# Gated cross-attention and FFN on one core: x2 of four chunks turned through HBM and VectorE, and three orders changed

## The chip, the cores and the metric

One Trainium2 chip, one of its cores. The metric is the device time of one execution in microseconds. The engines are TensorE (PE: matmuls and the transposes done by matmul), VectorE (DVE), ScalarE (ACT), GpSimd (POOL) and SyncE (SP), which here issues nearly all DMA transfers in one queue, in program order. TensorE has its operands in SBUF and writes PSUM. The engines run side by side, each through its own instructions in order, and meet at semaphores.

## What is computed

x and ctx are (4, 512, 512) in fp32; layernorm has no weights; 16 heads of 32; the softmax of a token runs over its own 16 x 16 scores (head against head), not over other tokens.

```python
Q = layernorm(x) @ Wq.T + bq; K = ctx @ Wk.T + bk; V = ctx @ Wv.T + bv      # each (b, s, 16, 32)
weight = softmax(einsum('bshd,bsgd->bshg', Q, K))
attn = einsum('bshg,bsgd->bshd', weight, V)
x2 = x + tanh(g_xattn) * (attn @ Wo.T + bo)
out = x2 + tanh(g_ffn) * (layernorm(x2) @ (weight_f * scale[:, None]).T + bias_f)
```

## The kernel before

The 2048 tokens are eight chunks of 256 (two tiles of 128 rows), and the program is a pipeline of steps 0 to 8, on every engine a function of the step i. Steps 2 to 5 are the same (a hardware loop on most engines). In such a step TensorE does, in this order: the scores of chunk i, the O layer of chunk i-1, the K and Q layers of chunk i+1, the weighted sum of V of chunk i (`attend`), eight transposes of the normalized x2 of chunk i-1 (`turn_x2`), the V layer of chunk i+1, and the F (FFN) layer of chunk i-1.

A layer's operands are split into a high part (fp32r, made by ACT) and a low part (the rest, made by DVE, for ctx by POOL), and a product is the sum of three: high by high, high by low, low by high. A left operand has to stand with its columns on the partitions. For x1 (the normalized x) of chunks 3 to 7 that is done without TensorE: DVE writes x1 in an order of 32-wide blocks (`x1_apply`), SP saves it to HBM (`save_x`) and loads it back in quads of partitions (`load_x_quads`), and one 32x32-block transpose on DVE (`x1_turn`) writes it to the second half of `raw_spare`. For x2 (normalized by `second_stats`, the root on POOL, and `second_apply`, into `v_or_norm`) the transposes are TensorE's, into the PSUM banks `turn_ps`; ACT (`x2_high`) and DVE (`turned_lo` with `x2_parts`) read them from there. `v_or_norm` also holds the V rows between `v_bias` and `save_v`.

The orders around the change, of step i:

- DVE: `scores_turn(i)`, `softmax_a(i)`, `x1_turn(i+1)`, `o_residual(i-1,0)`, `softmax_b(i)` with `o_residual(i-1,1)` behind it, the low parts of x1 of chunk i+1, `spread_first(i)`, stats and apply of x2 tile by tile, `norm_stats` and `x1_apply` of chunk i+2, the low parts of x2, `v_bias` twice, `attn_low(i,0)`, `attn_low(i,1)`, `f_residual` twice.
- ACT: `exp`, `x1_high(i+1)`, `k_bias`, `q_bias`, `attn_copy(i,0)`, `x2_high(i-1)`, `attn_high(i,0)`, `lay_keys(i+1)`, `attn_copy(i,1)`, `attn_high(i,1)`, `ctx_high(i+2)`.
- SP: `load_res(i)`, `load_ctx(i+2)`, `save_k`, `save_q`, `load_k`, `load_q` (all of i+1), `save_x(i+2)`, `save_v(i+1)`, `load_x_quads(i+2)`, `save_y(i-1)`, `load_v(i+1)`, `load_x(i+3)`.
- POOL: `spread_last(i)`, the two roots of x2, the root of x1, `x2_bias`, `res_bias`, `ctx_low(i+2)`.

`q_layer(i+1)` waits for the low parts of x1 of both tiles; `ctx_high(i+2)` waits for the load of ctx and for the end of `v_layer(i+1)`, since there is one `ctx_parts`; `k_layer(i+2)`, in the next step, waits for `ctx_low(i+2)`; `save_q` waits for both of `q_bias`. Step 6 has no F layer and begins with the K and Q layers of chunk 7.

## Time and profile before

| | us |
|---|---|
| median of 3 runs (282.07 to 284.26) | 283.91 |
| the profiled execution, whole | 282.85 |
| its span, first to last instruction | 281.1 |
| mean granted TensorE clock, share of full | 0.988 |

The span is what the profile shows; 1.75 us of the profiled execution lie outside it. In the timelines a start is in us from the span's start, and the brackets tell how long the engine stood idle before and what ended that. Step 4 runs from the score at 152.69 to the one at 184.57. A line such as L496 or L913 is a helper's and serves many tiles.

### The profile page before, as it was taken

Reading aid. Unit: us, or ns where it says so; the run is one execution under the profiler, and the core shown is the slowest. Engines: PE = TensorE matmul, PEld = TensorE weight load, DVE = VectorE, ACT = ScalarE, POOL = GpSimd, SP = SyncE. Lnnn points to the kernel's source line nnn. Section 1 sums busy time; section 2 is a strip of 40 time slices with the busy share of each in tenths; the row PEclk is TensorE's granted clock in tenths of the full one; section 3 lists DMA queues with packets and bytes.
Section 4 is the critical chain, followed back from the end, with each engine's and each line's share of the span. In section 5 each row is a group of like instructions: output and inputs, shape, how many; then the busy total and the mean of one; then the engine's idle time right before and its main releaser. Section 6 shows DMA issues by size and latency. Waiting matters only on the chain.

```text
span 281.1 us, 8653 instructions
## 1 busy us (share of the span) xinstructions
PE 267.5 (95%) x3516; PEld 236.4 (84%) x3516; DVE 197.6 (70%) x331; ACT 144.4 (51%) x276; POOL 88.4 (31%) x80
## 2 busy tenths in 40 slices
PE   7899998598999999999999999999999899999995
PEld 7789987497988898879988899889988798887775
DVE  2694459269886977479774987479774845598874
ACT  4656543854596236742387226932388332944700
POOL 4104000032158116232182125332181231802722
PEclk9999999779999999999999999999999999999999
DMA  6996769875787764767486863877387618263202
GB/s 220 338 386 215 235 217 231 253 195 115 251 263 221 166 225 148 234 175 195 148 246 206 217 221 123 238 206 186 147 231 219 153 77 234 70 126 78 100 37 112
DMA packets 71912, 53.83 MB, mean 191 GB/s; under 512 B 36688, under 2 KB 59984, under 8 KB 71888
## 3 DMA queue, kind: packets, MB, share of 16 engines
q1 hardware_dynamic: 71744, 52.97, 64.3%
q8 instruction: 17, 0.28, 0.5%
q10 hardware_dynamic: 144, 0.52, 0.5%
q14 instruction: 7, 0.06, 0.1%
HBM read 34.08 MB, written 19.40 MB: 190 GB/s over the span
## 4 chain that ended last, share of the span: by engine, by line
PE 63%; DMA 8%; SPq 7%; issue 7%; ACT 6%; POOL 4%; DVE 3%; DVEq 0%; POOLq 0%; ACTq 0%
PE acc L496 51%; PE score_ps L496 4%; ACT late L796 3%; PE score_ps L616 3%; DMA late<-wv_t 3%; PE attn_ps L638 3%; PE turn_ps L530 2%; SPq L350 2%; DMA k_rows<-k_scratch 2%; DMA v_scratch<-v_or_norm 2%; DMA q_pad<-q_scratch 1%; SPq L374 1%; SPq L335 1%; POOL late L1259 1%; POOL x_res L1253 1%
## 5 line engine op out<-in xcount | busy, mean ns | idle before, releaser
L496 PE MATMUL acc<-ctx_parts,wk_parts 128*128 128x256 f32 x384 | 49.7, 288 | 1.9 <-POOL ctx_parts L1247 1.4
L496 PEld LDWEIGHTS acc<-ctx_parts,wk_parts 128*128 128x128 f32 x384 | 48.1, 195 | 3.3 <-POOL ctx_parts L1247 1.6
L796 ACT ACTIVATE late<-attn_ps 32x256 f32<-32x256 f32 x124 | 46.5, 375 | 6.1 <-PE attn_ps L638 3.2
L1242 POOL TENSOR_TENSOR rstd<-var_eps,minus_half 128x1 f32<-128x1 f32 (+1 forms) x24 | 17.5, 728 | 96.1 <-DVE var_eps L937 96.1
L496 PE MATMUL acc<-wv_parts,ctx_parts 128*128 128x512 f32 x192 | 46.0, 394 | 0.8 <-ACT wv_parts L720 0.8
L496 PEld LDWEIGHTS acc<-wv_parts,ctx_parts 128*128 128x128 f32 x192 | 35.4, 188 | 8.2 <-issue 1.0
L496 PE MATMUL acc<-wo_parts,xa_parts 128*128 128x512 f32 x168 | 40.3, 394 | 0.7 <-ACT xa_parts L720 0.5
L496 PE MATMUL acc<-xa_parts,wq_parts 128*128 128x256 f32 x336 | 40.9, 280 | 0.0
L496 PEld LDWEIGHTS acc<-xa_parts,wq_parts 128*128 128x128 f32 x336 | 40.2, 188 | 0.3
L496 PEld LDWEIGHTS acc<-wo_parts,xa_parts 128*128 128x128 f32 x168 | 31.0, 188 | 8.0 <-ACT xa_parts L720 1.0
L496 PE MATMUL acc<-wf_parts,x_parts 128*128 128x512 f32 (+1 forms) x132 | 29.6, 379 | 0.0
L770 ACT ACTIVATE q_t<-acc,bq_col 128x256 f32<-128x256 f32 x32 | 13.4, 470 | 28.6 <-PE acc L496 28.5
L496 PEld LDWEIGHTS acc<-wf_parts,x_parts 128*128 128x128 f32 x132 | 24.0, 188 | 4.9 <-issue 0.2
L1253 POOL TENSOR_TENSOR x_res<-x_res,bo_row 128x512 f32<-128x512 f32 x16 | 22.5, 1425 | 17.0 <-DVE bf_row L1123 16.1
L1247 POOL TENSOR_TENSOR ctx_parts<-ctx_raw,ctx_parts 128x1024 fp32r<-128x1024 f32 x6 | 14.5, 2424 | 35.8 <-ACT ctx_parts L720 35.8
L913 DVE TENSOR_TENSOR xa_parts<-late,xa_parts 128x512 fp32r<-128x512 f32 x14 | 11.1, 790 | 20.6 <-ACT xa_parts L720 20.6
L770 ACT ACTIVATE k_t<-acc,bk_col 128x256 f32<-128x256 f32 x32 | 13.4, 470 | 22.0 <-PE acc L496 21.9
L784 ACT ACTIVATE k_keys<-k_rows 128x1024 f32<-128x1024 f32 x8 | 16.5, 2065 | 11.4 <-DMA k_rows<-k_scratch 11.4
L1266 POOL TENSOR_TENSOR spread<-probs_t,same_token 128x768 f32<-128x768 f32 x6 | 10.1, 1685 | 32.8 <-DVE probs_t L1032 32.8
L1259 POOL TENSOR_TENSOR late<-late,bf_row 128x512 f32<-128x512 f32 x14 | 18.6, 1343 | 4.5 <-DVE x_parts L913 3.4
L1002 DVE STREAM_TRANSPOSE turned<-score_ps 128x512 f32<-128x512 f32 x16 | 10.5, 694 | 12.4 <-PE score_ps L616 12.2
L751 ACT ACTIVATE probs<-probs 128x512 f32<-128x512 f32 x8 | 5.1, 632 | 24.8 <-DVE probs L1017 24.8
(89 smaller groups left out, 372.5 us busy)
## 6 DMA issues: line engine op xcount, KB each, us to landing
ctx_raw<-ctx_t SPq DMA_DIRECT2D x8, 512.0 KB, 4.4
x_norm<-x SPq DMA_DIRECT2D x8, 512.0 KB, 5.3
k_scratch<-k_t SPq DMA_DIRECT2D x8, 512.0 KB, 2.7
k_rows<-k_scratch SPq DMA_DIRECT2D x32, 128.0 KB, 3.2
q_pad<-q_scratch SPq DMA_DIRECT2D x32, 128.0 KB, 3.1
v_scratch<-v_or_norm SPq DMA_DIRECT2D x32, 128.0 KB, 2.1
v_keys<-v_scratch SPq DMA_DIRECT2D x16, 256.0 KB, 4.4
x_res<-x SPq DMA_DIRECT2D x8, 512.0 KB, 3.8
```

Of the source, the lines that this page charges most:

```text
L496: last = pe.matmul(dst, left(a, k), right(b, k), start=(n == 0), stop=(n == len(terms) - 1))
L616: last = pe.matmul(score_ps[r][HD * pair:HD * (pair + 1), ROWS * o:ROWS * (o + 1)], k_keys[half, n:n + 2].rearrange("p s g -> p (s g)"), q ...
L770: nc.scalar.activation(dst[:, :, m, :], acc[m // 2][:, TOK * (m % 2):TOK * (m % 2 + 1)].rearrange("p (t n) -> p t n", t=GROUPS), ACT.Ident ...
L784: nc.scalar.activation(k_keys[:].rearrange("p n (m q) -> p n m q", q=QH), k_rows[:].rearrange("p q m n -> p n m q"), ACT.Identity).then_in ...
L796: nc.scalar.activation(attn_rows(t, q), attn_block(t, q), ACT.Identity).then_inc(a_out, 1)
L913: return nc.vector.tensor_tensor(dst, src, hi.bitcast(F32), ALU.subtract)
L1002: nc.vector.transpose(by_half[:, b].rearrange("p e (s x) -> p e s x", s=2), score_ps[b][:].rearrange("p (e x s) -> p e s x", x=HT, s=2)).t ...
L1242: nc.gpsimd.tensor_tensor(rstd[which][:, t], var_eps[which][:, t], minus_half[:, t], ALU.pow).then_inc(n_rstd[which], count)
L1247: nc.gpsimd.tensor_tensor(ctx_parts[:, LO], ctx_raw[:], ctx_parts[:, HI].bitcast(F32), ALU.subtract).then_inc(ctx_lo, 1)
L1253: nc.gpsimd.tensor_tensor(x_res[:, t, :], x_res[:, t, :], bo_row[:], ALU.add).then_inc(res_biased, 1)
L1259: nc.gpsimd.tensor_tensor(x2_of(c)[:, t, :], x2_of(c)[:, t, :], bf_row[:], ALU.add).then_inc(x2_biased, 1)
L1266: nc.gpsimd.tensor_tensor(spread[:, first:].rearrange("p o h t -> p (o h) t"), probs_t[:, first:].rearrange("p o h -> p (o h)").unsqueeze( ...
```

## The change

For chunks 1 to 4, that is in steps 2 to 5, x2 takes x1's way. TensorE's eight transposes go. `second_apply` writes `v_or_norm` in the block order; SP saves it to a new HBM scratch (`save_x2`) and loads it back in four transfers (`load_x2_quads`); `x2_turn` on DVE transposes it into the half of `raw_spare` that x1 uses earlier in the step, and ACT and DVE make the high and low parts from there. DVE gets a step of its own for this (`bounced_step`), in which stats and apply of x2 come ahead of the low parts of x1 and of `softmax_b`. On SP `save_x2` is put first, `load_x2_quads` behind `load_res`, and `load_ctx` from ahead of `save_k` to behind `load_q`. POOL takes the roots of x2 ahead of `spread_last`. In all the repeated steps ACT takes `ctx_high(i+2)` ahead of `attn_copy(i,1)`, and DVE the two `f_residual` ahead of `attn_low(i,1)`. In the last two steps the second low part of x2 of chunk 6 and an F residual go behind the O residual of chunk 7.

```diff
+FIRST_BOUNCED_2 = 1
...
+        x2_quads = v_or_norm[:].rearrange("p t n -> p (t n)")
-        x1_t = raw_spare[:, TILES * D:].rearrange("p (k n) -> p k n", k=KC)
+        x_t = raw_spare[:, TILES * D:].rearrange("p (k n) -> p k n", k=KC)
...
+        def x2_by_pe(c):
+            return isinstance(c, int) and not FIRST_BOUNCED_2 <= c < CHUNKS - 3
+        def x2_source(c):
+            return turned_by_pe if x2_by_pe(c) else lambda t: x_t[:, :, P * t:P * (t + 1)]
...
+            def save_x2(c):
+                sp.wait_ge(n_done[1], TILES * (c + 1))
+                sp.sem_inc(sp_passed, 1)
+                sp.dma_start(x2_scratch.rearrange("(t p) n -> p t n", p=P), x2_norm[:]).then_inc(x2_saved, DMA)
+            def load_x2_quads(c):
+                sp.wait_ge(x2_saved, DMA * (c + 1 - FIRST_BOUNCED_2))
+                sp.sem_inc(sp_passed, 1)
+                for q in range(QH):
+                    sp.dma_start(x2_quads[HD * q:HD * (q + 1)].rearrange("p (a x) -> p a x", x=P),
+                                 x2_scratch.rearrange("(a s) (q x) -> q s a x", s=HD, q=QH)[q]
+                                 ).then_inc(x2_moved, DMA)
...
+                if not x2_by_pe(i - 1):
+                    save_x2(i - 1)
                 if exists(i) and not late_f(i - 1):
                     load_res(i)
+                if not x2_by_pe(i - 1):
+                    load_x2_quads(i - 1)
                 if late_f(i - 2):
                     save_y(i - 2, (1,))
-                if exists(i + 2):
+                if exists(i + 2) and x2_by_pe(i - 1):
                     load_ctx(i + 2)
                 if exists(i + 1):
                     save_k(i + 1)
                     save_q(i + 1)
                     load_k(i + 1)
                     load_q(i + 1)
+                if not x2_by_pe(i - 1):
+                    load_ctx(i + 2)
...
                 if exists(i - 1):
-                    turn_x2(i - 1, x1_read(i + 1) if first(i - 1) else x2_read(i - 2))
+                    if x2_by_pe(i - 1):
+                        turn_x2(i - 1, x1_read(i + 1) if first(i - 1) else x2_read(i - 2))
                     v_layer(i + 1)
...
                 lay_keys(i + 1)
+                if exists(i + 2):
+                    ctx_high(i + 2)
                 attn_copy(i, 1)
                 attn_high(i, 1)
-                if exists(i + 2):
-                    ctx_high(i + 2)
...
+            def x2_turn(c):
+                dve.wait_ge(x2_moved, DMA * QH * (c + 1 - FIRST_BOUNCED_2))
+                nc.vector.transpose(x_t.rearrange("p k (a s) -> p a k s", s=HD),
+                                    x2_quads.rearrange("p (a k r) -> p a k r", k=KC, r=HD)
+                                    ).then_inc(x2_turned, TILES)
...
+                if not x2_by_pe(c):
+                    dve.wait_ge(n_rstd[1], TILES * c + t + 1)
+                    nc.vector.tensor_scalar(
+                        x2_norm[:, t, :].rearrange("p (q k r) -> p k q r", q=QH, k=KC),
+                        x2_of(c)[:, t, :].rearrange("p (k q r) -> p k q r", k=KC, q=QH), moments[1][:, t, 0:1],
+                        rstd[1][:, t:t + 1], ALU.subtract, ALU.mult).then_inc(n_done[1], 1)
+                    return
...
+            def bounced_step(i):
+                scores_turn(i)
+                softmax_a(i)
+                o_residual(i - 1, 0)
+                second_stats(i - 1, 0)
+                x1_turn(i + 1)
+                o_residual(i - 1, 1)
+                second_stats(i - 1, 1)
+                second_apply(i - 1, 0)
+                second_apply(i - 1, 1)
+                turned_lo(xa_parts, x1_hi, x1_lo, i + 1, src=x1_source(i + 1))
+                softmax_b(i)
+                spread_first(i)
+                norm_stats(0, x_norm, i + 2)
+                x1_apply(i + 2)
+                x2_turn(i - 1)
+                v_bias(i + 1, 0)
+                turned_lo(x2_parts, x2_hi, x2_lo, i - 1, src=x2_source(i - 1))
+                v_bias(i + 1, 1)
+                attn_low(i, 0)
+                f_residual(i - 1, 0)
+                f_residual(i - 1, 1)
+                attn_low(i, 1)
...
             def last_softmax_step(i):
...
                 attn_low(i, 1)
-                turned_lo(x2_parts, x2_hi, x2_lo, i - 1, (1,))
-                f_residual(i - 1, 0)
             def last_step(i):
                 o_residual(i - 1, 0)
+                turned_lo(x2_parts, x2_hi, x2_lo, i - 2, (1,))
                 second_stats(i - 1, 0)
+                f_residual(i - 2, 0)
...
             def pool_step(i):
+                if not x2_by_pe(i - 1):
+                    root(1, i - 1, 0, 1)
+                    root(1, i - 1, 1, 1)
                 if exists(i) and not shared_spread(i):
                     spread_last(i)
-                if exists(i - 1):
+                if exists(i - 1) and x2_by_pe(i - 1):
                     root(1, i - 1, 0, 1)
                     root(1, i - 1, 1, 1)
```

## Rows read from the trace of the kernel before

**Rows 1.** The page, part 1: span and busy time of each engine.
```profile
span 281.1 us, 8653 instructions
PE 267.5 (95%) x3516; PEld 236.4 (84%) x3516; DVE 197.6 (70%) x331; ACT 144.4 (51%) x276; POOL 88.4 (31%) x80
```

**Rows 2.** Windows, score to score: stretch, length, busy us PE, PEld, DVE, ACT, POOL.
```profile
152.69:184.57 31.88, 31.88 (x434) 28.36 (x433) 23.97 (x41) 16.68 (x34) 11.07 (x9) 1.00 0.68 198
...
120.60:152.69 32.09, 31.89 (x434) 28.36 (x433) 24.31 (x41) 17.48 (x35) 11.04 (x9) 1.00 0.67 196
88.51:120.60 32.09, 31.93 (x434) 28.35 (x433) 23.24 (x39) 15.61 (x33) 11.06 (x9) 1.00 0.70 203
```

**Rows 3.** Timeline of PE, step 4: start us, length us, engine, line, operation, count.
```profile
152.69 1.59 PE L616 MATMUL score_ps<-q_pad,k_keys 64*32 64x64 f32 x128
...
165.45 5.79 PE L496 MATMUL acc<-xa_parts,wq_parts 128*128 128x256 f32 x48
171.17 1.51 PE L638 MATMUL attn_ps<-spread,v_keys 64*32 64x64 f32 x128
172.61 1.09 PE L530 MATMUL turn_ps<-ident,v_or_norm 128*128 128x128 f32 x8
173.46 5.74 PE L496 MATMUL acc<-wv_parts,ctx_parts 128*128 128x512 f32 x24
```

**Rows 4.** Timeline of DVE, step 4.
```profile
154.29 1.31 DVE L1002 STREAM_TRANSPOSE turned<-score_ps 128x512 f32<-128x512 f32 x2 [0.23 <-PE score_ps L616]
...
156.97 1.24 DVE L958 STREAM_TRANSPOSE raw_spare<-raw_spare 128x1024 f32<-128x1024 f32 x1
...
172.98 2.93 DVE L950 TENSOR_SCALAR raw_spare<-x_norm,moments,rstd 128x512 f32<-128x512 f32 x2 [0.88 <-POOL rstd L1242]
...
183.71 0.69 DVE L913 TENSOR_TENSOR xa_parts<-late,xa_parts 128x512 fp32r<-128x512 f32 x1 [3.18 <-ACT xa_parts L720]
```

**Rows 5.** Timeline of DVE, step 1.
```profile
67.54 0.74 DVE L1079 SCALAR_TENSOR_TENSOR late<-acc,tanh_g,x_res 128x512 f32<-128x512 f32 x1
...
69.47 0.75 DVE L1079 SCALAR_TENSOR_TENSOR late<-acc,tanh_g,x_res 128x512 f32<-128x512 f32 x1
...
71.41 0.55 DVE L965 TENSOR_SCALAR v_or_norm<-late,moments,rstd 128x512 f32<-128x512 f32 x1
72.40 0.55 DVE L965 TENSOR_SCALAR v_or_norm<-late,moments,rstd 128x512 f32<-128x512 f32 x1 [0.45 <-POOL rstd L1242]
...
78.81 1.00 DVE L950 TENSOR_SCALAR raw_spare<-x_norm,moments,rstd 128x512 f32<-128x512 f32 x2 [0.59 <-POOL rstd L1242]
```

**Rows 6.** Timeline of ACT, step 4.
```profile
177.72 2.08 ACT L784 ACTIVATE k_keys<-k_rows 128x1024 f32<-128x1024 f32 x1 [0.22 <-DMA k_rows<-k_scratch]
179.82 3.19 ACT L796 ACTIVATE late<-attn_ps 32x256 f32<-32x256 f32 x8
...
183.58 1.04 ACT L720 ACTIVATE ctx_parts<-ctx_raw 128x1024 fp32r<-128x1024 f32 x1
```

**Rows 7.** Timeline of SP's queue, step 4: start and length of the issues.
```profile
172.21 0.34 SPq L328 DMA_DIRECT2D q_scratch<-q_t  x1
...
177.27 0.38 SPq L357 DMA_DIRECT2D x_scratch<-raw_spare  x1
```

**Rows 8.** DMA view: issues by line, count, KB each, median us to landing.
```profile
ctx_raw<-ctx_t SPq DMA_DIRECT2D x8, 512.0 KB, 4.4
...
k_scratch<-k_t SPq DMA_DIRECT2D x8, 512.0 KB, 2.7
...
x_scratch<-raw_spare SPq DMA_DIRECT2D x5, 512.0 KB, 3.8
raw_spare<-x_scratch SPq DMA_DIRECT2D x20, 128.0 KB, 2.5
```

**Rows 9.** Timeline of PE, step 6: the K layer of chunk 7.
```profile
219.42 5.91 PE L496 MATMUL acc<-ctx_parts,wk_parts 128*128 128x256 f32 x48 [1.41 <-POOL ctx_parts L1247]
```

**Rows 10.** Timeline of DVE, step 6: low parts of the last x1.
```profile
222.66 1.29 DVE L913 TENSOR_TENSOR last_x_parts<-raw_spare,last_x_parts 128x512 fp32r<-128x512 f32 x2 [0.70 <-ACT last_x_parts L720]
```

More of the change, by code:

```diff
@@ L152, in gated_attention_kernel @@
         x_saved, x_moved = sem("x_saved"), sem("x_moved")
+        x2_saved, x2_moved = sem("x2_saved"), sem("x2_moved")
         y_saved = [sem(f"y_saved{t}") for t in range(TILES)]
@@ L186, in gated_attention_kernel @@
         k_scratch = nc.dram_tensor("k_scratch", (P, KC * TOK), F32, kind="Internal").ap()
+        x2_scratch = nc.dram_tensor("x2_scratch", (TOK, D), F32, kind="Internal").ap()
         x_scratch = nc.dram_tensor("x_scratch", (TOK, D), F32, kind="Internal").ap()
@@ L266, in x1_source @@
         def x1_source(c):
-            return turned_by_pe if by_pe(c) else lambda t: x1_t[:, :, P * t:P * (t + 1)]
+            return turned_by_pe if by_pe(c) else lambda t: x_t[:, :, P * t:P * (t + 1)]
+        def x2_by_pe(c):
+            return isinstance(c, int) and not FIRST_BOUNCED_2 <= c < CHUNKS - 3
+        def x2_source(c):
+            return turned_by_pe if x2_by_pe(c) else lambda t: x_t[:, :, P * t:P * (t + 1)]
         def at_parts(c):
@@ L741, in free @@
                     reached(act, f_mm, TILES * (c - 1) + t + 1 if isinstance(c, int) and c > 0 else TILES * c)
-                turned_hi(x2_parts, x2_turned, x2_hi, c, free, tiles)
+                turned_hi(x2_parts, x2_turned, x2_hi, c, free, tiles, x2_source(c))
             def ctx_high(c):
@@ L957, in x1_turn @@
                 dve.wait_ge(x_moved, DMA * QH * (c + 1 - FIRST_BOUNCED))
-                nc.vector.transpose(x1_t.rearrange("p k (a s) -> p a k s", s=HD),
+                nc.vector.transpose(x_t.rearrange("p k (a s) -> p a k s", s=HD),
                                     x_quads.rearrange("p (a k r) -> p a k r", k=KC, r=HD)
                                     ).then_inc(x1_turned, TILES)
+            def x2_turn(c):
+                dve.wait_ge(x2_moved, DMA * QH * (c + 1 - FIRST_BOUNCED_2))
+                nc.vector.transpose(x_t.rearrange("p k (a s) -> p a k s", s=HD),
+                                    x2_quads.rearrange("p (a k r) -> p a k r", k=KC, r=HD)
+                                    ).then_inc(x2_turned, TILES)
             def norm_apply(which, src, dst, c, tiles=(0, 1)):
@@ L1143, in second_step @@
                 attn_low(1, 0)
-                attn_low(1, 1)
                 f_residual(0, 0)
                 f_residual(0, 1)
+                attn_low(1, 1)
             def next_to_last_step(i):
@@ L1167, in vector_step @@
                     return first_step()
+                if not x2_by_pe(i - 1):
+                    return bounced_step(i)
                 if late_f(i - 1):
@@ L1193, in vector_step @@
                 attn_low(i, 0)
-                attn_low(i, 1)
                 f_residual(i - 1, 0)
                 f_residual(i - 1, 1)
+                attn_low(i, 1)
             def last_softmax_step(i):
@@ L1294, in pool_step @@
             def pool_step(i):
+                if not x2_by_pe(i - 1):
+                    root(1, i - 1, 0, 1)
+                    root(1, i - 1, 1, 1)
                 if exists(i) and not shared_spread(i):
                     spread_last(i)
-                if exists(i - 1):
+                if exists(i - 1) and x2_by_pe(i - 1):
                     root(1, i - 1, 0, 1)
```

## Prediction, made before the result was known

> **What bounds the kernel now.** I read the page first, then the windows from score to score, then the timelines of one repeated step engine by engine. The page shows TensorE busy 95% of the span [rows 1]. The windows sharpen it: step 4 lasts 31.88 us and TensorE is busy for all of it; steps 2 and 3 last 32.09 us, with some 0.2 us of gaps [rows 2]. VectorE is busy for 23 to 24 us of a step, ScalarE for 16 to 17, GpSimd for 11. So in the steps that the change touches only less work on TensorE can help, and only as long as everything else still comes in time. What has to come in time is read from the timelines: the Q layer needs x1's low parts 12.76 us after the score began (152.69 to 165.45), and the next score comes 19.12 us after the Q layer began [rows 2, 3].
>
> **The transposes (PE).** `turn_x2` starts 0.85 us ahead of the V layer, 172.61 to 173.46 [rows 3]. Without it V follows `attend` directly, so a step on TensorE alone is 31.03 us. Four steps give 3.4 us, and that is nearly the whole prize.
>
> **VectorE, up to the Q layer.** In the new step nine instructions or groups stand between the start of `scores_turn` (call it D) and the last low part of x1. From `scores_turn` to the place where `x1_turn` stood are 2.68 us (154.29 to 156.97 [rows 4]); there the O residual now starts. An O residual with its stats up to the next instruction takes 1.93 (67.54 to 69.47), `x1_turn` 1.24, the second residual with stats 1.94 (69.47 to 71.41), from the first apply to the second 0.99, the second apply 0.55 [rows 4, 5], the two low parts 1.29 [rows 10]: 10.6 us together, 10.5 if neighbours overlap as they do in the rows. The apply now writes in blocks. Its bounds are `x1_apply`, which writes in the same order: two took 1.00 us with GpSimd silent (step 1 [rows 5]), and 2.93 while GpSimd was adding biases (step 4 [rows 4]). I take the 0.5 each, because nothing is left in GpSimd's queue at that time but the roots that this stretch itself feeds. With D where it was, 1.60 after the score (154.29), x1 would be ready at 12.1 to 12.2, and the cover up to 12.76 would be 0.6 us. D may thus come up to 0.6 us later for nothing; every us beyond holds TensorE for as long.
>
> **What makes D later.** `attn_low(i,1)` now stands last in VectorE's step, with `scores_turn` behind it, and waits for `attn_high(i,1)`, which on ScalarE now stands behind `ctx_high(i+2)`, which waits for the load of ctx. That load is now issued behind `load_q`. Count from Q, the start of the Q layer (165.45). `save_q` went at Q+6.76, and the first issue behind `load_q`, which was x1's save, at Q+11.82 [rows 7]; nothing in the change moves these as long as `save_k` is through by then (second rival). So `load_ctx` goes at Q+11.82. Landing: x1's save took 3.8 us, counted over its five issues at this very place, and ctx 4.4 as a median of its own places [rows 8]; I take 3.9, nearest to the row with the same queue ahead of it: Q+15.7. ScalarE would have been free with `lay_keys` at Q+14.35 (177.72 and 2.08 [rows 6]), so it now stands for 1.4 us. Then `ctx_high` 1.04; from the copies' start to the start of `attn_low` 3.89 (179.82 to 183.71); `attn_low` 0.69 [rows 4, 6]: VectorE is free at Q+21.3. The next score comes at Q+18.27 (19.12 less 0.85), so D is 3.0 us after the score and not 1.6. x1 is ready at 13.5 to 13.7, the Q layer at 12.76: TensorE waits some 0.8 us in every step that follows such a step. The loop closes on itself (Q sets `load_ctx`, that sets D, that sets the next Q), so the wait repeats and does not grow.
>
> **x2's own way.** The second apply ends at D+9.3. The save lands some 3 us later (3.8 at most by its row); four loads take 1.9 us to issue by the rate of x1's, and land 2.5 after the last began [rows 8]: about D+17. `x2_turn` stands behind `softmax_b`, `spread_first`, `norm_stats` and `x1_apply`, which end at about D+20 as I add them up. So the round trip costs nothing; its cover is 3 us. `x2_turn` itself (1.24 by its twin) is done at about D+21.2. ScalarE takes x2's high parts behind the first copies, and TensorE wants them with the F layer, which begins one layer of 5.7 us (V's 5.74 [rows 3]) ahead of the next score, at Q+12.6 or D+23.2: cover over 1 us. The four `x2_turn`, 5 us of VectorE, thus cost nothing: an engine with 8 us idle in a step does them behind the deadline of x1. The low parts of x2 now come from SBUF instead of PSUM; the F layer wants them 1.9 us later still. The F residuals ahead of `attn_low(i,1)`, and the reorder of the last two steps, I cost at nothing: each moves an instruction under 1 us whose reader is TensorE work further on.
>
> The Trainium skill speaks against the exchange: "VectorE: DVE Perf Modes", Rules for kernel authors, sends a 128x128 transpose to TensorE if PSUM can take the result. By that rule a step would lose the difference of the two prices, 1.24 less 0.85 or 0.4 us, 1.6 in all; no run here compares the two. The rows above speak otherwise only because the two engines are not equally busy.
>
> **Step 6.** TensorE waits 1.41 us there for ctx's low part [rows 9]. `ctx_high` moves from 183.58 (Q+18.1 [rows 6]) to Q+15.7, 2.4 us earlier, or 1.6 earlier against a score that itself comes 0.85 earlier: the wait goes. But the Q layer of chunk 7 comes directly behind, at 1.6 (score) and 5.7 (K layer, as long as Q's 5.72 [rows 3]), 7.3 us after the score, and its x1 is ready at D+2.68, and 1.24 for the turn, 0.5 for the first high part (half of ctx's 1.04), 1.29 for the low parts and 0.1 between [rows 4, 6, 10]: 8.9 us. Before, Q began at 1.6+1.41+5.7 = 8.7. What is late next is thus x1, and the step loses 0.2.
>
> **The sum.** Step 2: 32.09 to 31.03, 1.06 less (in step 1 the load of ctx stands where it stood, so D is early). Step 3: 32.09 to 31.83, 0.26. Steps 4 and 5: 0.05 each. Step 6: 0.2 more. Together 1.2 us of the profiled execution's 282.85, giving 281.6; the median of the runs is 283.91, which would give 282.7. I forecast half-way, 282.2.
>
> **Rivals.**
>
> *ctx in time.* If the load lands by Q+14.9 or VectorE's chain is 0.8 shorter, TensorE never waits: 3.2 us more over steps 3 to 6. Gain 4.4, time 279.0. For it: ctx's 512 KB may follow the loads faster than a save. Against: the queue ahead of it is full with 1 MB of K and Q.
>
> *Slower: `save_k` behind x2's loads on SP.* The save of x2 goes at D+9.3, the four loads at about D+12.4 to D+14.3, `save_k` then, and its 2.7 us [rows 8] end at about D+17.2. `load_k` wants to go when `save_q` is issued, at Q+7.1 (172.21 and 0.34 [rows 7]), that is D+17.7. The margin is 0.5 us. If x2's save takes the 3.8 of its row, or the loads of x, x_res and V still hold the DMA engines, `load_k`, `load_q` and `load_ctx` slide, and with them D and the next Q, one for one. From 1.0 us of slide (a round trip 1.5 us longer than I add up) steps 3 to 6 cost 4 us more than forecast and the kernel is slower by 2.8, about 1%; at 2 us it takes 290. For it: 1 MB more per step in a queue with 68% busy DMA engines [rows 2]. Against: the DMA engines' load there is an average, and the Q save ahead falls in a quiet stretch.
>
> *The transposes gone, everything else hidden differently:* the applies meet GpSimd's work after all and cost 1.5 each [rows 4]. x1 is then 1.9 later, as is every Q from step 2 on; the time is 290. Against: GpSimd's queue, above.
>
> **Chances.** About 1% is what a measurement of this kernel can tell from no change. My forecast, with its own range of 280.5 to 284.5: 0.45. ctx in time, wholly or by half (from 0.4 us less wait per step it is over 1%): 0.30. `save_k` or a slower transfer: 0.20, of which about half is beyond 1%. The applies: 0.05. So faster by over 1% 0.30, within 1% 0.50, slower 0.20. The range for eight in ten reaches from the first rival to a slide of 1 us: 278.6 to 286.8.
>
> **What would show it.** Right: no `turn_ps` from `v_or_norm` in steps 2 to 5; ScalarE idle ahead of `ctx_high` until the load of ctx; `attn_low(i,1)` directly ahead of `scores_turn`, which starts some 3 us after the score; a gap of 0.8 us on TensorE ahead of the Q layer in steps 3 to 5, ended by x1's low part; steps of 31.0, 31.8, 31.8, 31.8. Wrong: a gap ahead of the F layer (then x2's way is the bound); VectorE idle at `x2_turn`; applies of 1.5 us; `load_k` waiting for `k_saved`; Q layers without a gap.

## The result and the profile after

| | before | after |
|---|---|---|
| median of 10 runs each, side by side, us | 282.28 (281.08 to 284.54) | 288.98 (287.34 to 292.57) |
| the profiled execution, whole, us | 282.85 | 291.15 |
| its span, us | 281.1 | 289.4 |

The ratio of after to before is 1.0225, with a 95% interval of 1.018 to 1.0271. The kernel became slower by 6 to 7 us; I had forecast 282.2, and no change within 1% as the likeliest verdict. The profiled execution of after lies 2.2 us above its median, so that the losses read from it below, 8.3 us in all, stand for 6.7 between the medians, and the profiles of the second, the fourth and the ninth experiment lie 2 to 4 us above theirs, so that single steps are read from these and not spans.

The page of after, part 1, answers to [rows 1], and the first line of its part 4 gives the shares of the chain that ended last:

```profile
span 289.4 us, 8617 instructions
PE 268.3 (93%) x3484; PEld 235.7 (81%) x3484; DVE 203.1 (70%) x335; ACT 145.3 (50%) x276; POOL 93.0 (32%) x80
...
PE 38%; DMA 20%; ACT 12%; SPq 10%; issue 9%; DVE 8%; POOL 4%; DVEq 0%; POOLq 0%; ACTq 0%
```

TensorE issues 32 instructions fewer (3516 before) and is busy 0.8 us longer, in a span that grew by 8.3. The transposes went, and idle time came in their place. Only 38% of the last chain is TensorE (63% before), and 20% are transfers (8% before).

Windows of after from score to score, with [rows 2] to compare: stretch, length, busy us of PE, PEld, DVE, ACT, POOL, granted clock, DMA share, GB/s. The five lines are steps 2 to 6.

```profile
87.95:120.15 32.20, 30.98 (x426) 27.60 (x425) 25.02 (x40) 13.82 (x26) 11.84 (x10) 1.00 0.77 225
120.15:153.44 33.29, 31.91 (x426) 27.67 (x425) 24.94 (x40) 16.06 (x32) 11.99 (x9) 1.00 0.76 219
153.44:187.12 33.68, 31.93 (x426) 27.63 (x425) 24.90 (x40) 16.63 (x34) 12.33 (x9) 1.00 0.74 213
187.12:220.84 33.72, 31.98 (x425) 27.61 (x424) 24.90 (x40) 16.69 (x34) 12.31 (x9) 1.00 0.75 219
220.84:252.55 31.71, 28.23 (x409) 25.39 (x408) 16.81 (x27) 15.68 (x34) 11.09 (x8) 0.95 0.52 141
```

Before, the five were 32.09, 32.09, 31.88, 31.86 and 27.85. The differences, 0.11, 1.20, 1.80, 1.86 and 3.86, are 8.83 us, less 0.56 by which the first score came earlier: the 8.3 of the span. From the last score to the end both kernels take 36.8 us. So nothing is lost in the tail, the loss of the repeated steps grows from the first to the third and stays, and step 6 loses most.

The timeline of TensorE in step 4 of after, beside [rows 3]: start, length, instruction, and in brackets the idle time ahead of it and what ended that.

```profile
153.44 1.59 PE L646 MATMUL score_ps<-q_pad,k_keys 64*32 64x64 f32 x128
154.96 5.80 PE L526 MATMUL acc<-wo_parts,xa_parts 128*128 128x512 f32 x24
161.87 6.18 PE L526 MATMUL acc<-ctx_parts,wk_parts 128*128 128x256 f32 x48 [1.11 <-DVE late L1124]
168.68 5.96 PE L526 MATMUL acc<-xa_parts,wq_parts 128*128 128x256 f32 x48 [0.64 <-ACT k_t L801]
174.57 1.51 PE L668 MATMUL attn_ps<-spread,v_keys 64*32 64x64 f32 x128
176.01 5.74 PE L526 MATMUL acc<-wv_parts,ctx_parts 128*128 128x512 f32 x24
```

V now follows the weighted sum of V directly, and no gap stands ahead of the F layer either. The two gaps, 1.75 us together, stand ahead of K and Q. K's is ended by the O residual (L1124), whose reading frees the PSUM bank; it is late because VectorE begins late. Q's bracket names ScalarE's bias of K, but the first half of the Q layer needs only the first two of those four, and they end at 166.38; the other thing it waits for are x1's low parts, which end at 168.54 (the line at 167.26 below). VectorE, in the same step, beside [rows 4]:

```profile
157.66 0.69 DVE L944 TENSOR_TENSOR xa_parts<-late,xa_parts 128x512 fp32r<-128x512 f32 x1 [3.29 <-ACT xa_parts L751]
158.30 1.31 DVE L1047 STREAM_TRANSPOSE turned<-score_ps 128x512 f32<-128x512 f32 x2
...
166.15 1.19 DVE L1015 TENSOR_SCALAR v_or_norm<-late,moments,rstd 128x512 f32<-128x512 f32 x2
167.26 1.28 DVE L944 TENSOR_TENSOR xa_parts<-raw_spare,xa_parts 128x512 fp32r<-128x512 f32 x2
...
178.12 1.23 DVE L996 STREAM_TRANSPOSE raw_spare<-v_or_norm 128x1024 f32<-128x1024 f32 x1
```

VectorE is idle for 3.29 us, makes `attn_low(3,1)`, and only then begins `scores_turn`, 4.86 us after the score instead of 1.60. ScalarE, which it waits for, stands for the load of ctx (beside [rows 6]):

```profile
181.29 2.09 ACT L815 ACTIVATE k_keys<-k_rows 128x1024 f32<-128x1024 f32 x1 [0.23 <-DMA k_rows<-k_scratch]
186.34 1.09 ACT L751 ACTIVATE ctx_parts<-ctx_raw 128x1024 fp32r<-128x1024 f32 x1 [2.96 <-DMA ctx_raw<-ctx_t]
```

The chain of waits, in order of time (start, length, what), goes round the loop once in every step. From the Q save of step 4 to the K layer of step 5, behind which the Q layer begins at 202.41:

```profile
175.62 2.94 DMA q_scratch<-q_t
...
180.71 5.61 DMA ctx_raw<-ctx_t
186.34 1.09 ACT ctx_parts L751
...
190.72 0.64 ACT xa_parts L751
...
194.79 0.67 DVE late L1124
195.60 6.19 PE acc L526 x48
```

That Q layer sets the next Q save and with it the next load of ctx. TensorE is one link of this loop, the queue of SyncE and a transfer the others. SyncE's issues in step 4, beside [rows 7]:

```profile
172.59 0.34 SPq L354 DMA_DIRECT2D k_scratch<-k_t  x1
175.62 0.34 SPq L339 DMA_DIRECT2D q_scratch<-q_t  x1
176.17 2.09 SPq L361 DMA_DIRECT2D k_rows<-k_scratch  x4
178.71 1.73 SPq L346 DMA_DIRECT2D q_pad<-q_scratch  x4
180.71 0.41 SPq L332 DMA_DIRECT2D ctx_raw<-ctx_t  x1
```

and the landings by line, beside [rows 8] (count, KB each, median us from issue to landing):

```profile
ctx_raw<-ctx_t SPq DMA_DIRECT2D x8, 512.0 KB, 5.6
...
k_scratch<-k_t SPq DMA_DIRECT2D x8, 512.0 KB, 4.5
...
x_scratch<-v_or_norm SPq DMA_DIRECT2D x4, 512.0 KB, 3.0
v_or_norm<-x_scratch SPq DMA_DIRECT2D x16, 128.0 KB, 2.6
```

(The last two are x2's; the view gives its scratch the name of x1's.) Step 6, beside [rows 9], and the granted clock in the first part of its Q layer:

```profile
223.70 5.91 PE L526 MATMUL acc<-ctx_parts,wk_parts 128*128 128x256 f32 x48 [1.27 <-POOL ctx_parts L1319]
231.82 7.38 PE L526 MATMUL acc<-last_x_parts,wq_parts 128*128 128x256 f32 x48 [2.21 <-ACT k_t L801]
...
231.82:237.00 5.18, 5.18 (x31) 5.18 (x32) 3.64 (x5) 1.08 (x4) 2.77 (x1) 0.67 0.27 104
```

K still waits for ctx's low part, Q waits 2.21 us more, and the Q layer itself takes 7.38 us instead of 5.76, at a granted clock of 0.67 for its first 5.18 us, which is between the two levels of 2.4 and 1.2 GHz.

### The profile page after: what moved, and what is told of

The parts are those of the page before. It is cut to its first block, busy times and chain, and to the rows that moved or that the text cites. A ratio compares the mean times of both kernels' runs of the same rounds, so it can differ in the third digit from the quotient of the medians.

```text
span 289.4 us, 8617 instructions
## 1 busy us (share of the span) xinstructions
PE 268.3 (93%) x3484; PEld 235.7 (81%) x3484; DVE 203.1 (70%) x335; ACT 145.3 (50%) x276; POOL 93.0 (32%) x80
## 4 chain that ended last, share of the span: by engine, by line
PE 38%; DMA 20%; ACT 12%; SPq 10%; issue 9%; DVE 8%; POOL 4%; DVEq 0%; POOLq 0%; ACTq 0%
PE acc L526 30%; DMA ctx_raw<-ctx_t 8%; ACT late L827 6%; DMA q_scratch<-q_t 4%; PE score_ps L526 4%; SPq L346 3%; DMA late<-wv_t 3%; SPq L361 2%; DMA q_pad<-q_scratch 2%; DMA k_scratch<-k_t 2%; ACT ctx_parts L751 1%; ACT k_t L801 1%; DMA v_scratch<-v_or_norm 1%; SPq L398 1%; DVE turned L1047 1%
## 5 line engine op out<-in xcount | busy, mean ns | idle before, releaser
L1338 POOL TENSOR_TENSOR spread<-probs_t,same_token 128x768 f32<-128x768 f32 x6 | 15.0, 2498 | 30.0 <-DVE probs_t L1077 30.0
L944 DVE TENSOR_TENSOR xa_parts<-late,xa_parts 128x512 fp32r<-128x512 f32 x14 | 12.4, 884 | 16.0 <-ACT xa_parts L751 16.0
L1116 DVE SCALAR_TENSOR_TENSOR late<-acc,tanh_g,late 128x512 f32<-128x512 f32 (+1 forms) x11 | 8.0, 726 | 17.0 <-PE acc L526 17.0
L1047 DVE STREAM_TRANSPOSE turned<-score_ps 128x512 f32<-128x512 f32 x16 | 10.5, 693 | 11.6 <-PE score_ps L646 11.4
```

What stands on the lines that cost most here:

```text
L944: return nc.vector.tensor_tensor(dst, src, hi.bitcast(F32), ALU.subtract)
L1047: nc.vector.transpose(by_half[:, b].rearrange("p e (s x) -> p e s x", s=2), score_ps[b][:].rearrange("p (e x s) -> p e s x", x=HT, s=2)).t ...
L1338: nc.gpsimd.tensor_tensor(spread[:, first:].rearrange("p o h t -> p (o h) t"), probs_t[:, first:].rearrange("p o h -> p (o h)").unsqueeze( ...
```

## The experiments

Two theories stood at first. *Theory 1*: the load of ctx, moved behind `load_q`, lands so late that ScalarE, `attn_low(i,1)` and `scores_turn` slide, and the loop above closes at more than TensorE's 31 us. *Theory 2*, my slower rival: x2's transfers stand ahead of `save_k` on SyncE and delay K's way. The ratios are against the kernel before, run on the same chip beside each.

### The load of ctx back ahead of `save_k`

```diff
-                if exists(i + 2) and x2_by_pe(i - 1):
+                if exists(i + 2):
                     load_ctx(i + 2)
...
                     load_q(i + 1)
-                if not x2_by_pe(i - 1):
-                    load_ctx(i + 2)
```

> The changed kernel with the load of ctx alone put back ahead of the save of K (behind the loads of x2). Theory 1, the loop through the late load of ctx (load of ctx behind load_q, landing 5.6 us later, ctx_high, second copies, attn_low, scores_turn, x1, Q layer): ctx lands before lay_keys ends, scores_turn starts about 2 us after the score instead of 4.9, TensorE no longer waits ahead of the K and Q layers, steps 3 to 5 take 31.0 to 31.3 us instead of 33.3 to 33.7, and the time is 278 to 280. Theory 2, x2's round trip and its traffic are to blame (save_k behind them on SP, K landing late): the save of K and the load of ctx now share the DMA engines, K's rows come 1 to 2 us late, steps stay at 32 to 33.7 us and the time at 283 to 289.

Measured: 288.53 us, ratio 1.0199 (1.012 to 1.0278); steps of 32.15, 33.40, 32.49, 32.19 and 30.50. ScalarE no longer waits for ctx in the repeated steps, and yet hardly anything is won. It now waits for the rows of K:

```profile
181.57 2.06 ACT L813 ACTIVATE k_keys<-k_rows 128x1024 f32<-128x1024 f32 x1 [1.80 <-DMA k_rows<-k_scratch]
```

On SyncE the load of ctx goes at 171.37, the save of K at 172.04, behind x2's four loads; that save now lands in 5.5 us as a median (2.7 before), and SyncE waits for it 14.9 us in seven times:

```profile
SPq L358 <- DMA k_scratch<-k_t: 14.9, 7, 2.9
```

Theory 1 alone falls: one late transfer has been exchanged for another on the same loop.

### ctx's high parts back behind the second copies

```diff
                 lay_keys(i + 1)
-                if exists(i + 2):
-                    ctx_high(i + 2)
                 attn_copy(i, 1)
                 attn_high(i, 1)
+                if exists(i + 2):
+                    ctx_high(i + 2)
```

> The changed kernel with ctx_high alone put back behind attn_high(i,1) on ScalarE; the load of ctx stays late. Theory 1: what made scores_turn late was that the second copies stood behind ctx_high, so scores_turn is back at about 1.6 us after the score, steps 2 to 5 take 31.0 us; ctx's low part then ends some 4 us after the next score, which the repeated steps cover (K layer 7.1 us after the score) and step 6 does not: K of chunk 7 waits 2 to 2.5 us there. Time 279 to 281. Theory 2 (x2's round trip): steps stay above 32 us and the time above 284.

Measured: 285.62 us, ratio 1.0047 (1.0001 to 1.0094). Most of the loss is gone with `ctx_high` out of VectorE's way, as theory 1 has it; `scores_turn` of step 4 stands 1.62 us after the score again. What keeps it from a gain is seen where steps 1 and 2 meet. In VectorE's timeline and in GpSimd's:

```profile
89.58 2.71 DVE L944 TENSOR_TENSOR xa_parts<-late,xa_parts 128x512 fp32r<-128x512 f32 x1
...
89.31 2.44 POOL L1319 TENSOR_TENSOR ctx_parts<-ctx_raw,ctx_parts 128x1024 fp32r<-128x1024 f32 x1 [1.40 <-ACT ctx_parts L751]
```

`attn_low`, which takes 0.69 alone, started inside GpSimd's low part of ctx and ended 0.54 after it. In step 6 K waits 2.66 us for that low part. So `ctx_high` put last gives up the long loop for a collision with GpSimd and a late K layer of chunk 7.

### The orders alone, x2 still turned by TensorE

The kernel before, with the load of ctx behind `load_q` in steps 2 to 5, `ctx_high` ahead of the second copies, and `attn_low(i,1)` last.

```diff
-                if exists(i + 2):
+                if exists(i + 2) and first(i - 1):
                     load_ctx(i + 2)
...
                     load_q(i + 1)
+                if exists(i + 2) and not first(i - 1):
+                    load_ctx(i + 2)
...
                 lay_keys(i + 1)
+                if exists(i + 2):
+                    ctx_high(i + 2)
                 attn_copy(i, 1)
                 attn_high(i, 1)
-                if exists(i + 2):
-                    ctx_high(i + 2)
...
                 attn_low(i, 0)
-                attn_low(i, 1)
                 f_residual(i - 1, 0)
                 f_residual(i - 1, 1)
+                attn_low(i, 1)
```

> The kernel before, x2 still turned by TensorE, with the three orders of the change alone in the repeated steps: load of ctx behind load_q (steps 2 to 5), ctx_high ahead of the second copies, attn_low(i,1) behind the F residuals. Theory 1: scores_turn starts 4 us after the score, x1 comes some 9.8 us later, TensorE waits about 1.3 us in steps 3 to 5 and step 6 loses 1.4: time 286 to 288 against 282.3 before. Theory 2 (x2's round trip is to blame): no change, 282 to 283.

Measured: 293.81 us, ratio 1.0334 (1.0232 to 1.0435): slower than the whole change, without any of x2's transfers. In step 4:

```profile
165.12 6.08 PE L498 MATMUL acc<-ctx_parts,wk_parts 128*128 128x256 f32 x48 [1.61 <-DVE late L1081]
...
188.99 1.06 ACT L722 ACTIVATE ctx_parts<-ctx_raw 128x1024 fp32r<-128x1024 f32 x1 [3.40 <-DMA ctx_raw<-ctx_t]
```

The loop is the same: ScalarE waits 3.40 for ctx, `scores_turn` (160.43) comes 4.17 after the score (156.26), and K waits 1.61 for the O residual. I had expected too little here, because I had counted only Q's wait for x1. K's wait for the O residual comes first: here VectorE does the first residual behind `x1_turn`, 3.83 us after it began `scores_turn` (164.26 less 160.43), where the change has it 2.68 after (160.98 less 158.30). Theory 2 alone falls.

### The save of x1 later

In the changed kernel the save of x1 goes 0.6 us behind the load of ctx. Here it goes behind the save of V.

```diff
-                if exists(i + 2):
-                    save_x(i + 2)
                 if exists(i + 1):
                     save_v(i + 1)
+                if exists(i + 2):
+                    save_x(i + 2)
```

> The changed kernel with x1's save (save_x) put behind the save of V on SP, so that nothing follows the load of ctx in the queue for some 2 us. Theory A, the load of ctx lands at 5.6 us and not at 3.9 because x1's save, issued 0.6 us behind it, shares the DMA engines with it: ctx lands 4.0 us after its issue, D is 1.6 us earlier, steps 3 to 5 take 32 us, time 282 to 284. Theory B, it lands late because of the K and Q loads ahead of it or because reading ctx is itself slow: 5.4 to 5.8 us as before, time 288 to 290.

Measured: 289.5 us, ratio 1.02 (1.0118 to 1.0283). In the profile ctx still lands in 5.3 us as a median, 4.6 in step 4, and ScalarE still waits 1.7 to 2.1 for it in steps 3 to 5. Steps 4 and 5 are 1.0 to 1.3 us shorter than in the changed kernel, but step 2 is 2.8 us longer (35.03), with the first O residual waiting 2.72 us for the save of an output, and the median is no better. Sharing with the save of x1 directly behind is thus a part of the long landing, and not the whole of it.

### The load of ctx at the head of the step

There, behind the load of x and ahead of `save_x2`, SyncE merely waits for the applies of x2, in step 4 of the changed kernel from 160.9 to 167.4.

```diff
                 if not x2_by_pe(i - 1):
+                    load_ctx(i + 2)
                     save_x2(i - 1)
...
                     load_q(i + 1)
-                if not x2_by_pe(i - 1):
-                    load_ctx(i + 2)
```

> The changed kernel with the load of ctx alone moved, to the head of SP's step ahead of save_x2. Theory 1 alone (what costs time is that ctx lands late): ctx lands some 12 us after the score, long before ScalarE is at ctx_high; scores_turn starts 2 us after the score, steps 3 to 5 take 31.0 to 31.5 us, time 278 to 280. Theory 1 with theory 2 beside it (the save and loads of x2 delay the save of K and so K's rows, as in the run with the load of ctx ahead of save_k): K's rows still come 1 to 2 us late, scores_turn stays at 3 us or more, steps 32 to 32.5 us, time 282 to 284.

Measured: 279.21 us, ratio 0.9871 (0.9798 to 0.9945): faster than both kernels. The windows of steps 2 to 6:

```profile
88.03:119.38 31.35, 30.94 (x426) 27.60 (x425) 25.34 (x40) 15.79 (x32) 13.86 (x10) 1.00 0.80 233
119.38:150.49 31.11, 31.11 (x426) 27.61 (x425) 24.95 (x40) 16.57 (x34) 12.26 (x9) 1.00 0.86 244
150.49:181.49 31.00, 31.00 (x426) 27.54 (x425) 24.84 (x40) 16.70 (x34) 12.25 (x9) 1.00 0.84 236
181.49:212.49 31.00, 31.00 (x426) 27.54 (x425) 24.86 (x40) 16.44 (x34) 12.25 (x9) 1.00 0.84 237
212.49:239.74 27.25, 26.74 (x410) 23.95 (x409) 16.80 (x27) 12.64 (x27) 8.49 (x7) 1.00 0.54 147
```

Steps 4 and 5 are 31.00 us with TensorE busy for all of it. SyncE issues the load 6 us after the score, where the changed kernel did so 27 us after it (153.44 to 180.71), and ScalarE takes `ctx_high` with no wait:

```profile
156.53 0.40 SPq L332 DMA_DIRECT2D ctx_raw<-ctx_t  x1
161.58 0.37 SPq L382 DMA_DIRECT2D x_scratch<-v_or_norm  x1
...
177.64 1.04 ACT L750 ACTIVATE ctx_parts<-ctx_raw 128x1024 fp32r<-128x1024 f32 x1
```

One moved DMA separates this kernel from the changed one. Its landing is hardly shorter there (5.1 us as a median over all eight loads, 5.6 in the changed kernel), but nobody waits for it. Theory 1 holds in this form: the load cost time behind Q's loads and beside K's save, and none that is seen at the head of the step.

### The same, and the load of the residual's x behind `load_q`

```diff
-                if exists(i) and not late_f(i - 1):
+                if exists(i) and not late_f(i - 1) and x2_by_pe(i - 1):
                     load_res(i)
...
-                if late_f(i - 1):
+                if late_f(i - 1) or not x2_by_pe(i - 1):
                     load_res(i)
```

> The kernel of the run e6 with the load of x for the residual also moved, from between the save and the loads of x2 to behind load_q, so that only x2's own transfers stand ahead of the save of K. Theory 1 with theory 2: K's save lands about 1 us earlier than in e6, K's rows are in time, steps 31.0 to 31.3 us, 277.5 to 279.5; that is 1 to 4 us less than e6. Theory 1 alone: no difference to e6, both 278 to 280. The load moved may itself be late for the O residual of the next step (which has 10 us); I expect not.

Measured: 285.05 us, ratio 1.0021 (0.9975 to 1.0068), not the gain that I expected. K's save did land faster (3.5 us, 4.2 in the experiment above), but GpSimd now waits some 8 us for the load ahead of the bias of x_res, with the low part of ctx queued behind it, and in step 6 K waits for that:

```profile
214.27 2.58 POOL L1324 TENSOR_TENSOR x_res<-x_res,bo_row 128x512 f32<-128x512 f32 x2 [8.62 <-DMA x_res<-x]
216.81 2.80 POOL L1318 TENSOR_TENSOR ctx_parts<-ctx_raw,ctx_parts 128x1024 fp32r<-128x1024 f32 x1
...
219.66 7.44 PE L525 MATMUL acc<-ctx_parts,wk_parts 128*128 128x256 f32 x48 [3.21 <-POOL ctx_parts L1318]
```

It is the pattern of the change once more: a load put late in SyncE's queue, and behind its reader, on the reader's engine, an operation of another chunk that TensorE wants.

### Both orders of ctx put back

The load ahead of `save_k` as in the first experiment, and `ctx_high` last as in the second.

```diff
-                if exists(i + 2) and x2_by_pe(i - 1):
+                if exists(i + 2):
                     load_ctx(i + 2)
...
-                if not x2_by_pe(i - 1):
-                    load_ctx(i + 2)
...
-                if exists(i + 2):
-                    ctx_high(i + 2)
                 attn_copy(i, 1)
                 attn_high(i, 1)
+                if exists(i + 2):
+                    ctx_high(i + 2)
```

> The changed kernel with both orders of ctx put back: the load ahead of save_k and ctx_high last on ScalarE. Theory: the second copies wait only for lay_keys, so scores_turn is at 2 us; but ctx's low part on GpSimd now begins when attn_low(i,1), which the change put behind the F residuals, is due on VectorE, and holds it up to 2.5 us where it comes first (as in steps 1 and 2 of the run with ctx_high last); and K of chunk 7 waits 2.5 to 3.5 us in step 6. Time 282 to 285. If the orders of ctx were the whole of the loss: 278 to 280.

Measured: 289.49 us, ratio 1.025 (1.018 to 1.0321), more than expected. The rows of K are late for ScalarE (19.7 us over seven waits, 11.4 over seven before), and in step 6 K waits 3.63 us for the low part of ctx. So the loss of the first experiment doesn't go with `ctx_high` out of the way; it sits in K's rows.

### x2's transfers taken out of the first experiment

`save_x2` and `load_x2_quads` are gone and `x2_turn` waits for the second apply instead, so x2 isn't exchanged between the quads of partitions; all else is as in the first experiment.

```diff
                 if not x2_by_pe(i - 1):
-                    save_x2(i - 1)
...
-                if not x2_by_pe(i - 1):
-                    load_x2_quads(i - 1)
...
-                dve.wait_ge(x2_moved, DMA * QH * (c + 1 - FIRST_BOUNCED_2))
+                dve.wait_ge(n_done[1], TILES * (c + 1))
```

> The run e1 (load of ctx ahead of save_k) without the save and the loads of x2: x2_turn reads v_or_norm as the apply wrote it, so the F layer of chunks 1 to 4 works on rows that are not turned across quadrants. It measures what x2's transfers cost. Theory 2 (they delay the save of K on SP and K's rows on the DMA engines): K's rows come at Q+12.2 instead of Q+14.2, scores_turn at 2 us, steps 31.0 to 31.2, 278 to 280 against 288.5 for e1. Theory 1 alone (only ctx): no more than 1 us less than e1.

Measured: 278.14 us, ratio 0.9817 (0.9761 to 0.9874), steps of 31.17, 31.02, 31.03, 31.03 and 27.31; K's save lands in 3.5 us and SyncE waits for it 2.8 us in two times, not 14.9 in seven. With the load of ctx ahead of `save_k`, x2's transfers thus cost some 10 us, and that is more than their traffic: without them SyncE doesn't wait for the applies of x2, and the load of ctx goes 9.5 us after the score of step 4 (150.66 to 160.13) and 4.5 ahead of K's save, where the first experiment issued it 18.1 us after the score (153.28 to 171.37) and 0.7 ahead of that save. The kernel with all of x2's transfers and the load of ctx at the head of the step takes 279.21, about 1 us more than this one. Theory 2 names the cost of the first experiment, not that of the change.

### The orders alone, with the load of ctx in its old place

The third experiment without its edit of SyncE's order:

```diff
                 lay_keys(i + 1)
+                if exists(i + 2):
+                    ctx_high(i + 2)
                 attn_copy(i, 1)
                 attn_high(i, 1)
-                if exists(i + 2):
-                    ctx_high(i + 2)
...
                 attn_low(i, 0)
-                attn_low(i, 1)
                 f_residual(i - 1, 0)
                 f_residual(i - 1, 1)
+                attn_low(i, 1)
```

> The kernel before with the two orders alone (ctx's high parts ahead of the attention's second copies, the F residuals ahead of the second low part), the load of ctx where it stood, x2 still turned by TensorE. If the loss of the changed kernel comes from the place of the load of ctx and not from the orders as such: ctx is in long before ScalarE wants it, the second low part ends early, steps 2 to 5 stay at 31.9 to 32.1 us, and the wait of the K layer of chunk 7 (1.41 us) goes for one of under 1 us ahead of its Q layer: 281 to 283 us. If the orders themselves close the loop: steps of 33 us and more, 288 us or above. What this kernel gains is the share of the orders in the gain of the kernel with the load of ctx at the head of the step; the rest is that of the transposes.

Measured: 283.27 us, ratio 1.0016 (0.999 to 1.0042). The steps 3 to 5 of its profile are 31.81 to 31.82 us, TensorE busy throughout, and in step 6 (26.92) the wait of 1.41 us ahead of K is gone, with 0.24 ahead of Q in its place. Step 2 gives that back: it takes 33.52 us, with 1.30 ahead of the O layer.

```profile
95.83 5.74 PE L496 MATMUL acc<-wo_parts,xa_parts 128*128 128x512 f32 x24 [1.30 <-DVE late L1071]
...
93.55 1.56 DVE L913 TENSOR_TENSOR xa_parts<-late,xa_parts 128x512 fp32r<-128x512 f32 x1 [3.80 <-ACT xa_parts L720]
```

This wait isn't the change's. The change also puts `attn_low(1,1)` behind the F residuals in step 1 of VectorE; this edit and that of the third experiment (1.34 us at the same place) leave it ahead of them. There it comes late, since ScalarE takes `ctx_high` first, runs beside GpSimd's low part of ctx (92.10 to 94.56), and holds up the F residuals that the O layer waits for. In the changed kernel no gap stands ahead of that layer. So the orders cost nothing in sum as they ran here, and with step 1 as in the change they might gain about 1 us; no run shows that. The difference to the third experiment, 1.0016 against 1.0334 or some 9 us, is that of one DMA's place.

### The load of ctx at the head of the step, once more

No further edit.

> The kernel of e6_ctx_load_first once more, in five rounds beside the one above: 278 to 280.5 us, 3 to 5 below the kernel before, steps 2 to 5 of 31.0 to 31.4 us.

Measured: 280.85 us, ratio 0.9911 (0.9879 to 0.9943); steps of 31.96, 31.35, 31.02, 31.03 and 28.01. That is a little more than expected (278 to 280.5). The gain over the kernel before is 0.9 to 1.3% in the two series. Beside the orders alone (1.0016) it is 1.05%, some 3 us, but the 1.30 us in step 2 of that kernel is not the transposes'. Their own worth, once every load has its place, is read from steps 4 and 5: 31.02 and 31.03 against 31.82 and 31.81, so 0.8 us a step for the 0.85 forecast.

All places of the load of ctx side by side, each with the early `ctx_high` and, in the repeated steps, the late `attn_low(i,1)`; the place of the first column is in both cases ahead of `save_k`, behind x2's loads where there are any:

| ratio to before | ahead of `save_k` | behind `load_q` | head of the step |
|---|---|---|---|
| x2 turned by TensorE | 1.0016 | 1.0334 | not tried |
| x2 turned by HBM and VectorE | 1.0199 | 1.0225 (the change) | 0.9871, 0.9911 |

## Why the prediction was wrong, by its own steps

**The step that failed** is the landing of the load of ctx: "I take 3.9, nearest to the row with the same queue ahead of it". It took 5.6 us as a median, in steps 2 to 5 one by one 5.67, 5.53, 5.61 and 5.81. I had preferred the save of another tensor at that place (3.8) to the row of ctx's own loads (4.4), and even 4.4 would have been 1.2 short. The rest of that working stands nearly as it was. The issue came at Q+12.03 (180.71 less 168.68) for the forecast Q+11.82. Put 12.03 and 5.61 into the prediction's own sum, and VectorE is free at Q+12.03+5.61+1.04+3.89+0.69 = Q+23.26; the next score came at Q+18.44, so `scores_turn` comes 4.8 us after it, where the trace has 4.86 for step 4 and 4.91 for step 5 (192.03). With 10.24 for VectorE's chain (158.30 to the end of the low parts at 168.54) x1 is ready 15.1 us after the score; the Q layer began at 15.24, and 15.24 and 18.44 are the step of 33.68. The mechanism was right, its size off: steps 3 to 5 are 1.5, 1.9 and 1.9 us longer than forecast. Step 2 is 1.2 longer (32.20 for 31.03), and that is the gap of 1.22 ahead of its V layer, which no run explains. Step 6 is 3.7 longer (31.71 for 28.05). With a first score that comes 0.56 earlier these make up the 9.5 us between the 281.6 forecast for the profiled execution and its 291.15.

**That the wait would stand ahead of Q** was half right. K's wait for the O residual, 1.11 of the 1.75 us, was not in the prediction. With x2 on VectorE it adds nothing to the loop, since Q would wait for x1 until the same time; with x2 on TensorE (third experiment) it is what the loop costs.

**Step 6.** "The wait goes" was wrong: it followed from the early load. `ctx_high` began at Q+17.65 (220.06 less 202.41) and not at Q+15.7, and K still waits 1.27 us. But that wait is hidden by the next: Q begins when x1's low parts are done and, behind x1's high parts on ScalarE, the first two biases of K (231.62 and 231.69). That is 10.98 us after the score, 2.24 later than the 8.74 before, where I had forecast 0.2. The Q layer then takes 1.62 us longer (7.38 for 5.76) at the lower clock, a cost that stands nowhere in the prediction's sum. The two are the 3.86 us that the step lost.

**The transposes** were sized right: 0.85 us a step forecast, seen as 31.00 us in steps 4 and 5 of the kernel with the load at the head (31.03 forecast). **VectorE's chain**: 10.24 measured for 10.5 forecast, the two applies 1.19 together, not 2.93. **x2's own way** is hidden: no idle time at `x2_turn` (178.12), whose last load went at about 171.9 and takes 2.6, which is a cover of 3.6 us for the forecast 3; no gap ahead of F. **The tail** is unchanged at 36.8 us.

**The rivals.** *ctx in time* is what the head of the step makes true: forecast 279.0, measured 279.21 and 280.85. The *slower* one, K's save behind x2's loads, wasn't the cause in the changed kernel: `load_k` went at Q+7.5 in step 4, for a forecast Q+7.1, and ScalarE waited 0.23 us for K's rows. But it was close: the first experiment, which adds one load at that place, runs into it for 10 us. *The applies* didn't slow down.

**The rule weighed in the prediction.** The Trainium skill, "VectorE: DVE Perf Modes", Rules for kernel authors, would send these transposes to TensorE. By it this change should have lost, and it did; but the runs put the loss elsewhere. VectorE's transpose takes 1.23 us, longer than the 0.85 on TensorE, and the kernel with the load of ctx at the head of the step still has shorter steps 4 and 5 than the one with TensorE's transposes and the orders alone, 31.0 us against 31.8. Here, where TensorE is busy for the whole step, the measurement decides against the rule.

**What stays open**: why the load of ctx takes 5.6 us there. The save of x1 behind it explains a part; x2's transfers don't (5.8 without them, in the third experiment); the eight loads of K and Q, 1 MB issued from 4.5 us ahead of it on, are left, and no run took them away. How full the queue is there is seen: while the load of ctx lands in step 4 the DMA engines are busy for 0.94 of the time (180.71 to 186.32), against 0.84 at the place of x1's save in the kernel before (177.27 to 181.07) and 0.69 at the old place of the load (162.91 to 167.31). Nor is the gap explained that stands ahead of V in step 2 of every kernel without `turn_x2`: 0.2 to 1.6 us, and 0.41 and 1.00 in two profiles of one and the same kernel.

## What to carry to other kernels

Where a change moves a load, follow it round: who reads it, what stands behind that reader on its engine, and whether that in the end releases the next issue of the same load; in such a loop every microsecond of landing is paid in every step, while the saved TensorE time is only paid out if the loop is shorter than TensorE's step. Cost a landing by the slowest row of the same transfer, not by a faster one of another tensor, and even that as a lower bound where the queue ahead is full (4.4 by the row, 5.6 measured). Ask whether the queue has a stretch in which it merely waits: there a landing of 5.1 us cost nothing here. And a reorder that is needed to make room is worth a run of its own, without the edit that it serves.

## What the runs showed of the hardware

*VectorE and GpSimd shut each other out.* `attn_low` of 0.69 us took 2.71 when it began 0.27 us into GpSimd's low part of ctx, and 2.51 when it began 0.48 into it (123.14 and 122.66), ending 0.54 and 0.55 after it. The other way round, in the changed kernel: `spread_last` on GpSimd began 0.12 us into VectorE's spread and took 2.69, where before it took 1.47:

```profile
171.04 1.49 DVE L1094 TENSOR_TENSOR spread<-probs_t,same_token 128x1280 f32<-128x1280 f32 x1
...
171.16 2.69 POOL L1338 TENSOR_TENSOR spread<-probs_t,same_token 128x768 f32<-128x768 f32 x1 [4.41 <-DVE probs_t L1077]
```

The Trainium skill, "SBUF — State Buffer", section "SBUF: two separate sides", says that the two engines share a pair of ports which whoever starts first holds for its whole instruction, among them a VectorE operation with two SBUF inputs. These three pairs agree: the later one ends 0.54, 0.55 and 1.32 us after the earlier, a little under its own length.

*The granted clock after a gap.* In step 6 a layer of 48 matmuls that followed a gap of 2.21 us took 7.38 us in the changed kernel, and after gaps of 2.66, 3.21 and 3.63 in the second, sixth and seventh experiment 7.44 to 7.48; in all four the granted clock over its first 5.18 us was 0.67. After gaps of 1.41 (before) and 1.39 (the last experiment) it took 5.91 and 5.85, at a granted clock of 1.00. So the longer waits were paid for with 1.5 us more.

*The landing of one and the same 512 KB* went from 4.4 us to 5.6 as a median with its place in the queue, and that of K's save from 2.7 to 5.5 (the first experiment).
